# Second attention: which queue stores the projections, and which loads queries, keys and values

**Profiler page.** One profiled execution on the slowest core, in us unless ns is written; L12 is line 12 of the kernel. 1 busy time (PEld: TensorE's weight loads), 2 busy tenths in 40 slices (PEclk: granted clock), 3 DMA queues, 4 the chain that ended last, 5 costly groups with the idle time before them and its releaser, 6 DMA issues.

```text
span 895.2 us, 19348 instructions
## 1 busy us (share of the span) xinstructions
PE 787.2 (88%) x6140; PEld 666.0 (74%) x6141; DVE 422.8 (47%) x1000; ACT 311.8 (35%) x862; POOL 364.8 (41%) x795
## 2 busy tenths in 40 slices
PE   6997999999986999999992589998786999999990
PEld 3775888888773799999991359783673899999980
DVE  7243545557637433333324516997338333333325
ACT  3332545455524233333331550012240333333330
POOL 5862354340130666666652130000032566666640
PEclk8685899999986999999997599999997999999995
DMA  7492564565382111111114089500971111111116
GB/s 222 108 240 67 130 142 123 145 158 103 133 327 95 45 46 46 45 51 50 51 38 141 1 217 232 80 24 27 322 266 72 38 51 48 48 51 46 45 28 211
DMA packets 60858, 96.50 MB, mean 108 GB/s; under 512 B 26223, under 2 KB 44356, under 8 KB 60808
## 3 DMA queue, kind: packets, MB, share of 16 engines
q1 hardware_dynamic: 42248, 59.60, 24.3%
q0 software_dynamic: 18560, 36.24, 13.9%
HBM read 65.51 MB, written 31.52 MB: 108 GB/s over the span
## 4 chain that ended last, share of the span: by engine, by line
PE 64%; DVE 15%; issue 6%; DMA 5%; POOL 4%; ACT 3%; SPq 2%; DVEq 0%; POOLq 0%
PE ps L1398 14%; PE ps L1406 10%; PE ps L1410 7%; PE ps L1774 4%; PE ps L747 3%; PE ps L723 3%; DVE x_sb L1340 2%; PE ps L772 2%; PE ps L1389 2%; PE ps L1792 2%; PE ps L792 2%; DVE arena L1686 2%; PE ps L380 2%; PE ps L816 2%; PE ps L858 1%
## 5 line engine op out<-in xcount | busy, mean ns | idle before, releaser
L1440 ACT ACTIVATE arena<-ps,b1s 128x128 f32<-128x128 f32 x468 | 129.5, 376 | 254.4 <-PE ps L1410 153.8
L1398 PE MATMUL ps<-arena 128*128 x936 | 165.4, 327 | 1.5 <-DVE rt L1305 1.5
L1398 PEld LDWEIGHTS ps<-arena 128*128 128x128 f32 x936 | 150.3, 190 | 2.4 <-issue 2.1
L1406 PE MATMUL ps<-xnT 128*128 128x128 f32 x936 | 117.5, 275 | 3.0 <-DVE xnT L1298 3.0
L1406 PEld LDWEIGHTS ps<-xnT 128*128 128x128 f32 x936 | 114.4, 192 | 4.0 <-DVE xnT L1298 4.0
L272 POOL TENSOR_TENSOR rstd<-veps,cst 128x4 f32<-128x4 f32 (+1 forms) x10 | 11.5, 1154 | 201.5 <-DVE veps L266 201.5
L603 DVE TENSOR_REDUCE rt<-ps 98x2 f32<-98x392 f32 x96 | 53.2, 563 | 79.7 <-PE ps L772 79.5
L1454 POOL TENSOR_TENSOR credit<-credit 1x1 f32<-1x1 f32 x306 | 57.8, 189 | 77.0 <-DVE rt L1305 34.3
L1462 POOL DMA_INDIRECT xnT<-xnd,gcur x78 | 78.6, 1007 | 16.2 <-issue 14.9
L1007 ACT ACTIVATE arena<-ps 98x392 f32<-98x392 f32 x96 | 47.0, 499 | 84.6 <-PE ps L792 84.0
L1410 PE MATMUL ps<-xnT,rt 64*128 64x128 f32 x936 | 73.2, 289 | 0.0
(11 more groups left out here) (215 smaller groups left out, 1310.2 us busy)
## 6 DMA issues: line engine op xcount, KB each, us to landing
arena<-in_w SPq DMA_DIRECT2D x16, 576.0 KB, 7.6
arena<-in_w1a SPq DMA_DIRECT2D x16, 384.0 KB, 6.0
arena<-yd SPq DMA_DIRECT2D x8, 768.0 KB, 7.1
kk<-kd SPq DMA_DIRECT2D x48, 96.0 KB
qq<-qd SPq DMA_DIRECT2D x16, 264.0 KB
qd<-arena POOLq DMA_DIRECT2D x16, 224.0 KB, 5.8
qq<-qd SPq DMA_DIRECT2D x16, 192.0 KB
arena<-in_w1b SPq DMA_DIRECT2D x16, 192.0 KB, 6.5
```

The lines of the kernel that those rows point to most:

```text
L1398: last = mm(ps[:, DOWN, 0:C], hidT[r][:, f, :], w2s[:, e, f, :], start=f == 0, stop=f == FT - 1)
L1406: mm(hidden(r, f), wcura[r][:, f * P:(f + 1) * P], xgT[:, 0, :], start=f < 2, stop=False, skip_group_check=True)
L1440: last = nc.scalar.activation(hidT[r][:, f, :], hidden(r, f), ACT.Gelu, bias=b1s[l][:, bass.ds(e * FT + f, 1)])
```

**Old kernel.**

| | before |
|---|---|
| median of 3 runs | 894.55 us (893.41 to 896.85) |
| the profiled execution's own time | 897.03 us |
| its span in the profile | 895.2 us |
| busy: TensorE, VectorE, ScalarE, POOL | 787.2, 422.8, 311.8, 364.8 us |
| DMA hardware queue | 42248 packets, 59.60 MB, 24.3% of 16 engines |
| DMA software queue | 18560 packets, 36.24 MB, 13.9% of 16 engines |
| chain that ended last | PE 64%, DVE 15%, issue 6%, DMA 5%, POOL 4% |

**Reference program.**

```python
def _dilate_attention(q, k, v, head_dim, scale, ksz, dil):
    B, d, H, W = q.shape
    nh = d // head_dim
    L = H * W
    kk = ksz * ksz
    qr = q.reshape(B, nh, head_dim, L)
    kp = _unfold(k, ksz, dil).reshape(B, nh, head_dim, kk, L)
    vp = _unfold(v, ksz, dil).reshape(B, nh, head_dim, kk, L)
    attn = jnp.einsum('bncl,bnckl->bnlk', qr, kp) * scale
    attn = jax.nn.softmax(attn, axis=-1)
    out = jnp.einsum('bnlk,bnckl->bnlc', attn, vp)
    return jnp.transpose(out, (0, 2, 1, 3)).reshape(B, H, W, d)
...
for g in range(G):
    qkv = jnp.einsum('oi,bihw->bohw', qkv_w, xg[g])
    qkv = qkv.reshape(nd, 3, B, gd // 3, H, W)
    for i in range(nd):
        outs.append(_dilate_attention(qkv[i, 0], qkv[i, 1], qkv[i, 2], hd, scale, KSZ, DILATIONS[i]))
```

**Change tried.** Before, SP issues the first phase's stores and eight of the nine loads; POOL issues the first load (queries of index 2) and then the stores of the second and third phase. After, SP issues all twelve stores, each when its unit is staged, and nothing else until the results are ready; POOL issues all nine loads in the order in which their phases are stored, keys of index 2 directly behind queries of index 2.

```diff
         def attn1_sync(sp):
 
-            store_qkv(sp, 0)
-            sp.wait_ge(s_("edges_clear"), len(k_edges))
-            sp.wait_ge(s_("qkv_out0"), 16 * STORES)
-            load_qkv(sp, 2, 1)
-            sp.wait_ge(s_("qkv_out1"), 16 * STORES)
-            for i, t in ((1, 0), (1, 1), (2, 2)):
-                load_qkv(sp, i, t)
-            sp.wait_ge(s_("qkv_out2"), 16 * STORES)
-            for i, t in ((0, 0), (0, 1), (1, 2), (0, 2)):
-                load_qkv(sp, i, t)
+            for phase in range(3):
+                store_qkv(sp, phase)
             for i in LAST_FIRST:
                 sp.wait_ge(s_("acc_ready"), position(i) + 1)
                 for quarter in range(4):
...
             for b in range(BLKS):
                 ln_power(pool, 2, range(b, b + 1))
             pool.wait_ge(s_("edges_clear"), len(k_edges))
-            pool.wait_ge(s_("qkv_out0"), 16 * STORES)
-            load_qkv(pool, 2, 0)
-            store_qkv(pool, 1)
-            store_qkv(pool, 2)
+            for phase, tensors in ((0, ((2, 0), (2, 1))), (1, ((1, 0), (1, 1), (2, 2))), (2, ((0, 0), (0, 1), (1, 2), (0, 2)))):
+                pool.wait_ge(s_(f"qkv_out{phase}"), 16 * STORES)
+                for i, t in tensors:
+                    load_qkv(pool, i, t)
```

**Estimate beforehand.** The prediction took the loads of dilation 3 to bound the kernel before the channel sums, delays passing to the end; +3 us keys, +1.5 us stores and +1 us clock made +5.5 us, 900 us, range 894.5 to 907.

**Effect.** The kernel now needs 0.65% more time.

| | before | after |
|---|---|---|
| median of 17 runs each | 895.37 us (890.9 to 897.78) | 900.93 us (895.12 to 904.09) |
| ratio to before, 95% interval | | 1.0065 (1.0047 to 1.0083) |
| span of the profiled execution | 895.2 us | 898.7 us |
| packets of all transfers | 60858 | 46139 |
| bytes of all transfers | 96.50 MB | 96.51 MB |

What follows compares the result with a forecast made beforehand.

Steps and rivals of the forecast that it cites:

- What bounds the stretch: Between second attention's projections and first channel sums: loads of dilation 3 bind, TensorE then runs 32.99 us gapless, delays pass one for one.
- +3 us: Dilation 3 loads: keys behind queries on POOL, last issue ending about 2.7 us after 527.07, land near 537.5.
- +1.5 us: Same microseconds: SP's earlier second group of stores shares the 16 full DMA engines with the critical loads; an estimate.
- The sum of 5.5 us: Whole kernel: +3 us keys, +1.5 us stores and +1 us clock, giving 900 us.
- The flight: Dilation 3 keys on POOL: assumed the same flight of about 8 us as the queries' 7.92 us before.
- its rival: Dilation 3 loads: DMA bytes alone bind, queries and keys land together near 535 us; time unchanged or slightly lower, 894 us.
- The term for the clock, +1 us: TensorE before its channel sums: longer idle time comes back as a lower clock (0.70 for 5 us after the present gap).
- The gain off the path: Earlier second and third groups: dilation 2 keys land well ahead of 550.48, but TensorE has no gap there, so nothing gained.
- The prediction's far side: POOL's issues slow down under 36 loads and leave a gap in TensorE's work, giving about 906 us.

**Why the prediction was right in size and wrong in its parts.**

**The cause.** The change gave the stores of the second and third group a queue of their own, with no critical load ahead of them. They then share the 16 DMA engines with the queries and keys of dilation 3 (eight loads, 1.64 MB, called critical here), for which VectorE and TensorE wait. From the first load issue to VectorE's first product 4.38 MB moved instead of 2.11 MB, and the product came after 15.14 us instead of 10.02. Of the stores at least 1.08 MB were issued after the last critical load and moved before it had landed. With the stores held back until the keys had landed, the same loads on the same queue were there after 11.10 us, with 1.64 MB moved (the kernel still took 901.86 us, because the later loads, which need those stores, were then late). With the queues exchanged (critical loads on SP, stores alone on POOL) it was 16.36 us and 4.91 MB, and the kernel took 900.64 us, like the change itself (900.93). With queries and keys on SP ahead of the stores it was 10.55 us and 2.15 MB, and the kernel took 895.45 us against 895.1 before. The page "DMA: Bandwidth & Descriptors" of the Trainium skill, section "Queues, rings and completion order", states the mechanism: each DMA engine "round-robins between the queue rows it has work for", a packet at a time. The traces agree in that both queues moved bytes side by side: in the changed kernel the hardware queue moved 2.65 MB of stores while the software queue moved the 1.64 MB of critical loads (and 0.08 MB of the next group); that the turns go packet by packet is not shown. The same section says that on each engine descriptors are consumed in ring order. The trace agrees: with the stores behind the loads in SP's queue only 0.5 MB got through beside them.

**What bounds the stretch** was named rightly: the last critical load, VectorE's first products, then 33 us of TensorE without a gap, so that a delay passes to the end. TensorE's sums started 5.12 us later, counted from the first load issue, and ended 5.67 us later; the medians differ by 5.56 us (895.37 and 900.93), by the ratio of 1.0065 it is 5.8.

**One step failed: the issue order and the stores were priced as two separate terms.** The prediction gave +3 us to the keys standing behind the queries on POOL, with a flight (from the start of the last issue to landing) of about 8 us as before, and +1.5 us to the stores that SP now issued earlier. The runs show that neither costs much without the other. With only the key loads moved to POOL behind the queries, and the stores behind both, the first product came 0.91 us later, and the kernel took 897.14 us (ratio 1.0024). With the stores moved to SP, from 1.3 us earlier than before, the keys ahead of them on SP and the other loads on POOL, it came 0.35 us later, and the kernel again took 897.14 us (ratio 1.0018, not clear of the noise). Both together cost 5.12 us. What let the stores in was that no critical load stood ahead of them in their queue any longer; 1.3 us of earlier issue alone did not.

**How much of the 5.12 us belongs to which term depends on the order in which they are taken.** From the kernel before, moving the keys costs 0.91 us, and letting the stores in beside them adds 4.21; the stores held back give nearly the same, 15.14 - 11.10 = 4.04 us. Taken so, the +3 was about three times too large and the +1.5 nearly three times too small, and the two errors cancelled. With the stores moved first it is 0.35 us, and the keys then cost 4.77. Along the chain of the changed kernel the last critical issue began 2.56 us later and flew 2.49 us longer. (The 7.92 us of flight before count from the start of the last issue; counted so, the prediction's own rows give +2.6 and not +3 for the order.) The sum of 5.5 us is therefore in part luck: the prediction had no count behind its +1.5 and no reason why the two should add up.

**The flight was no constant.** It was 7.92 us for the queries before, 10.41 us for the keys after, 6.20 us with the keys behind the queries and no store between them, and 6.37 us with the stores held back. The bytes beside the critical loads could have been counted ahead: a unit is staged each 1.8 us, so SP would begin the last of its eight stores (384 KB each, 3.1 MB in all) by about 10 us after the first load issue (10.3 measured), while only 0.47 MB had moved beside the loads before. The 2.27 MB more that moved are 5.4 us at the 418 GB/s that stores alone reach, an estimate. The prediction brought up the bytes only for its rival, on the side of no loss; with the stores counted in, they point to the loss.

**The term for the clock, +1 us, is not shown.** The channel sums of the first two dilations took 33.54 us instead of 32.99, with a granted clock of 0.58 in their first 5 us (0.69 before), behind a wait of 9.1 us instead of 4.0: about half of the term. But a longer wait did not go with a lower clock: in the run with the keys put back on SP, TensorE had waited only 4.4 us, the clock in the first 5 us was 0.50, and the sums took 34.24 us. That the longer wait cost the 0.55 us is not shown.

**The gain off the path** came as predicted and bought nothing: the second group of loads started 10.65 us after the first load issue instead of 13.64, VectorE's wait of 7.01 us for the keys of dilation 2 vanished, and it waited for TensorE instead, which had work without a gap before as well. The prediction's far side, that POOL's issues would slow down under 36 loads, did not come: from the fifth load on each took 0.65 to 0.66 us, the last as the fifth.

**What to carry to other kernels.**

Count the bytes that move between a critical load's issue and its first use, and compare them with the load's own; where the DMA engines are full, the excess is the delay to look for. (Where they are not, bytes alone don't give the time: with the stores held back 1.64 MB took 11.10 us, before the change 2.11 MB took 10.02.) Bulk stores that nobody waits for yet belong behind the critical loads in the same queue: a queue of their own, as a split of loads and stores by engine gives it, lets them take turns with the loads. Two moves can delay a first use by 5 us together where each alone delays it by under 1, so try the parts both alone and with the other before blaming one.

**What the runs showed of the hardware.**

Loads on the software queue and loads on the hardware queue both lost when the other queue carried stores (first product after 15.14 and 16.36 us, the last transfer 10.41 and 10.11 us), so neither queue kept its loads safe. On the hardware queue the issues slowed down too: SP's four key issues took 4.90 us beside the stores on POOL's queue, and 2.09 us where SP issued the same eight loads with the stores behind them. The loads go in far fewer packets by the software queue (the eight critical loads are 1.64 MB in 544 packets; the whole kernel fell from 60858 packets to 46139 with the same bytes), and yet are no faster. In the stretch from 548 to 554 us, where loads alone are in flight, either queue moved about 200 GB/s with the engines full; stores alone reached 418 GB/s.

```profile
548.00:554.00 6.00, 6.00 (x39) 6.00 (x39) 3.52 (x4) 0.49 (x1) 0.00 (x0) 1.00 1.24 200
```

```profile
548.00:554.00 6.00, 6.00 (x39) 6.00 (x38) 3.84 (x4) 0.35 (x1) 4.29 (x7) 1.00 1.06 196
```

The first of these stretches is of the kernel before (loads on the hardware queue), the second of the kernel after (software queue).
